# First half of the edges ranked in two parts, count strips of 12, 12, 17 and 20 destinations, gather table stored from two queues

**Trace summary.** How to read it: one execution, slowest core, us unless ns; L and a number is a source line. 1 busy time by engine, 2 the same in 40 slices (tenths; PEclk the granted TensorE clock), 3 DMA queues, 4 the chain that set the end, 5 groups by cost and what they waited for, 6 DMA issues and landing times.

```text
span 3352.9 us, 42476 instructions
## 1 busy us (share of the span) xinstructions
PE 2039.5 (61%) x12094; PEld 1522.0 (45%) x12095; DVE 1628.1 (49%) x3867; ACT 1359.5 (41%) x3336; POOL 2285.8 (68%) x2359
## 2 busy tenths in 40 slices
PE   0027887875858176555655555656666666666657
PEld 0014444433424066555655555535545555555544
DVE  7849999981232242222222222335445454444452
ACT  3237777740121064343543343244343353333322
POOL 0677777777677677777777777377777777777700
PEclk9996566557978555555555555578777786777678
DMA  1000000005911132222222222153333332323271
GB/s 37 1 1 2 2 2 2 2 2 80 164 11 21 28 74 57 52 53 54 53 53 53 53 53 49 35 138 83 77 79 79 79 78 76 78 77 78 64 169 40
DMA packets 182963, 183.42 MB, mean 55 GB/s; under 512 B 78966, under 2 KB 155746, under 8 KB 181987
## 3 DMA queue, kind: packets, MB, share of 16 engines
q1 hardware_dynamic: 107313, 101.77, 14.8%
q0 software_dynamic: 75424, 78.83, 10.2%
HBM read 153.48 MB, written 26.94 MB: 54 GB/s over the span
## 4 chain that ended last, share of the span: by engine, by line
POOL 61%; issue 22%; PE 7%; DVE 5%; DMA 3%; SPq 0%; PEld 0%; ACT 0%; PEldq 0%; DVEq 0%; POOLq 0%; ACTq 0%
POOL adj_again_middle L1413 38%; POOL sorted_edges L260 23%; PE psum L1533 2%; DMA adj_again_middle<-gather_table,gidx_s 2%; PE psum L1569 2%; DVE adj_again_middle L1485 1%; PE psum L1037 1%; DVE runs L393 1%; DMA l_v<-in_L_gnn_beta 1%; PE psum L1034 1%; PE psum L1993 0%; DVE picked L364 0%; DVE rank L402 0%; PEld psum L1569 0%; PE psum L2294 0%
## 5 line engine op out<-in xcount | busy, mean ns | idle before, releaser
L1413 POOL DMA_INDIRECT adj_again_middle<-gather_table,gidx_s x1568 | 1511.0, 964 | 542.3 <-issue 470.0
L260 POOL DMA_INDIRECT sorted_edges<-rec,row_i x784 | 772.9, 986 | 358.3 <-issue 264.7
L1485 DVE TENSOR_TENSOR adj_again_middle<-adj_again_middle,psum 128x256 f32<-128x256 f32 x1176 | 442.9, 418 | 1146.3 <-DMA adj_again_middle<-gather_table,gidx_s 837.6
L1533 PE MATMUL psum<-rel_parts,oh_t 128*128 128x96 bf16 (+1 forms) x4704 | 567.7, 289 | 705.1 <-DVE adj_again_middle L1485 558.1
L1453 ACT ACTIVATE adj_again_middle<-cst,lo_s 128x125 f32<-128x125 f32 x1664 | 527.1, 388 | 1074.2 <-PE psum L1569 1070.2
L1533 PEld LDWEIGHTS psum<-rel_parts,oh_t 128*128 128x128 bf16 x4704 | 417.1, 127 | 826.0 <-issue 579.5
L1569 PE MATMUL psum<-adj_again_middle,oh_s 128*125 x3328 | 741.9, 382 | 23.8 <-issue 18.0
L1569 PEld LDWEIGHTS psum<-adj_again_middle,oh_s 128*125 128x125 f32 x3328 | 662.9, 288 | 51.7 <-issue 44.2
L651 PE MATMUL psum<-oh_dst,oh_src 128*125 128x500 bf16 x784 | 408.7, 595 | 99.5 <-DVE oh_dst L607 81.5
L1457 ACT ACTIVATE oh_s<-adj_again_middle,cst 128x500 f32<-128x500 f32 x416 | 296.1, 712 | 13.6
L651 PEld LDWEIGHTS psum<-oh_dst,oh_src 128*125 128x125 bf16 x784 | 147.7, 188 | 291.6 <-issue 182.1
(11 more groups left out here) (374 smaller groups left out, 1085.1 us busy)
## 6 DMA issues: line engine op xcount, KB each, us to landing
tb<-sorted_types SPq DMA_DIRECT2D x392, 128.0 KB, 3.2
adj_again_middle<-gather_table,gidx_s POOLq DMA_INDIRECT x1568, 2.6
adj_saved<-adj SPq DMA_DIRECT2D x6, 2734.4 KB
sorted_edges<-rec,row_i POOLq DMA_INDIRECT x784
adj_again_middle<-adj_saved SPq DMA_DIRECT2D x3, 2734.4 KB
adj_again_last<-adj_saved SPq DMA_DIRECT2D x2, 2734.4 KB
adj_again_first<-adj_saved SPq DMA_DIRECT2D x1, 2734.4 KB
gather_table<-scaled SPq DMA_DIRECT2D x12, 224.0 KB
```

What stands on the lines that cost most here:

```text
L260: nc.gpsimd.indirect_dma_start(rec_d[c // HC], bass.IndirectOffsetOnAxis(ap=row_i[:, c:c + 1], axis=0), rec[:, c, :], None).then_inc(sent. ...
L1413: nc.gpsimd.indirect_dma_start(gx[g % DEEP][:, k, :], None, table_d[d], bass.IndirectOffsetOnAxis(ap=gidx_s[:, t:t + 1], axis=0),).then_in ...
L1485: mul = v.tensor_tensor(part_prod[:, u * SUB:(u + 1) * SUB, s, :].rearrange("p g (a f) -> p g a f", a=2), rows[:, :, s * d // 2:(s + 1) * ...
L1533: mm = nc.tensor.matmul(ps_rel[:, k * RS:k * RS + W], oh_t[g % (AHEAD + 1)][:, (u * SUB + k) * P:(u * SUB + k + 1) * P], rel_parts[:, s, : ...
```

**Old kernel.**

- time, median of 3 (lowest to highest): 3353.07 us (3350.88 to 3358.08)
- the profiled execution's own time: 3354.74 us
- its span in the profile: 3352.9 us
- mean granted TensorE clock, share of full: 0.677
- busy: PE / DVE / ACT / POOL: 61% / 49% / 41% / 68%
- chain that ended last, by engine: POOL 61%, issue 22%, PE 7%, DVE 5%, DMA 3%
- of it on the gathers (L1413) / on the record sends (L260): 38% / 23%

**Reference program.**

```python
src, dst = sorted_by_dst(randint(3125), 3125 * uniform() ** 2)     # 100,000 edges
x = layernorm(x + L0_gcn(x, src, dst))                # two A-normalised products, log_softmax
x = layernorm(x + L1(x, src, dst))                    # segment_sum(x[src], dst), then an MLP
def comp_layer(x, rel, ...):                          # run twice, 64 -> 128 -> 64 features
    for half in (first 50,000 edges, last 50,000 edges):
        row, col = src[half], dst[half]
        m = ccorr(x[col], rel[edge_type[half]]) @ W_half * norm[:, None]
        res_half = segment_sum(m, row)                # norm from the counts of row in this half
    out = (res_in + res_out + ccorr(x, loop_rel) @ w_loop) / 3 + bias
    return tanh(batchnorm(out))
x = layernorm(x + L2(comp_layer, comp_layer))
x = layernorm(x + L3(x, src, dst))                    # segment_sum(h[src], dst), Linear, BN, elu, + x
```

**Patch.** Three things. The ranks of the first half are made for columns 0 to 195 and then for 196 to 391, with the 0/1 rows and counts also made in two parts; each part is announced by itself, so that GpSimd's first send waits for the first 196 columns alone. In the count, the strips are 12 destinations wide in the first two quarters of the pairs, 17 in the third and 20 in the last; in the first quarter two pairs share a base and one addition; and 28 of the 196 one-hot matrices of sources are made by VectorE instead of ScalarE. The gather table's second half is stored from ScalarE's queue, the first from SyncE's. Further up, the constants gain the columns `by_quad` (1 for the first quarter's rows) and `window_of` (the strip's width).

```diff
+QUARTER_PAIRS = PAIRS // 4
+WINDOWS = (12, 12, 17, WIN)
+VECTOR_QUADS = frozenset(range(3, NQ, 7))
 RUNS = 3
+RANK_PARTS = ((0, 0, HC // 2), (0, HC // 2, HC), (1, 0, HC))
+RANKED_AT = [h * HC + first for h, first, _ in RANK_PARTS]
...
+assert RANKED_AT[1] <= LAST and FIRST_SENT <= RANKED_AT[1]
...
+def pair_window(n):
+    return WINDOWS[n // QUARTER_PAIRS]
+UNITS = [(n, n + 1) for n in range(0, QUARTER_PAIRS, 2)] + [(n,) for n in range(QUARTER_PAIRS, PAIRS)]
+UNIT_OF = {n: u for u, pairs in enumerate(UNITS) for n in pairs}
...
                 for c in range(first, past):
+                    if c in RANKED_AT:
+                        pool.wait_ge(ranked.sem, RANKED_AT.index(c) + 1)
                     if c % HC == 0:
-                        pool.wait_ge(ranked.sem, c // HC + 1)
                         pool.wait_ge(store.sem, store.base)
...
-                    for k in range(BLOCKS):
-                        v.tensor_scalar(picked[:, 0, k, :], key[:, 0:HC], kvals[:, k:k + 1], 0.0, ALU.is_equal, ALU.add,
-                                        accum_out=cnt[:, 0, k:k + 1]).then_inc(picked_in[0].sem, 1)
+                    for of, (_, first, past) in zip((cnt_first[:], cnt[:, 0, :]), RANK_PARTS):
+                        for k in range(BLOCKS):
+                            v.tensor_scalar(picked[:, 0, k, first:past], key[:, first:past], kvals[:, k:k + 1], 0.0, ALU.is_equal, ALU.add,
+                                            accum_out=of[:, k:k + 1]).then_inc(picked_in[0].sem, 1)
+                    dve.wait_ge(picked_in[0].sem, 2 * BLOCKS)
+                    v.tensor_tensor(cnt[:, 0, :], cnt[:, 0, :], cnt_first[:], ALU.add).then_inc(picked_in[0].sem, 1)
...
-                    for h in range(2):
-                        at = slice(h * HC, (h + 1) * HC)
-                        bases(h)
-                        dve.wait_ge(picked_in[h].sem, BLOCKS)
-                        done = 2 * BLOCKS * h
+                    for part_, (h, first, past) in enumerate(RANK_PARTS):
+                        n = past - first
+                        at = slice(h * HC + first, h * HC + past)
+                        if first == 0:
+                            bases(h)
+                            dve.wait_ge(picked_in[h].sem, BLOCKS if h else 2 * BLOCKS + 1)
+                        else:
+                            link(v.tensor_tensor(base[:, h, :], base[:, h, :], cnt_first[:], ALU.add))
+                        done = 2 * BLOCKS * part_
 
                         def scan(k):
                             if k >= RUNS:
                                 dve.wait_ge(ranking.sem, done + 2 * (k - RUNS) + 3)
-                            v.tensor_tensor_scan(runs[:, k % RUNS, :], picked[:, h, k, :], src_f[:, at], base[:, h, k:k + 1],
+                            v.tensor_tensor_scan(runs[:, k % RUNS, 0:n], picked[:, h, k, first:past], src_f[:, at], base[:, h, k:k + 1],
                                                  ALU.add, ALU.bypass).then_inc(ranking.sem, 1)
...
-                            v.copy_predicated(rank[:, at], picked[:, h, k, :].bitcast(I32), runs[:, k % RUNS, :]).then_inc(ranking.sem, 1)
+                            v.copy_predicated(rank[:, at], picked[:, h, k, first:past].bitcast(I32), runs[:, k % RUNS, 0:n]).then_inc(ranking.sem, 1)
...
+                    link(v.tensor_reduce(quad_first[:], pair_base[:, 0, :], AX.X, ALU.min))
+                    link(v.tensor_scalar(past_it[:, 0, :], pair_base[:, 0, :], quad_first[:], by_quad, ALU.subtract, ALU.mult))
+                    link(v.tensor_tensor(pair_base[:, 0, :], pair_base[:, 0, :], past_it[:, 0, :], ALU.subtract))
                     link(v.tensor_tensor(past_it[:], ends[:, 1, :, :], pair_base[:], ALU.subtract))
+                    link(v.tensor_tensor(past_it[:], past_it[:], window_of.rearrange("p (h a) -> p h a", a=1).to_broadcast([QUADS, 2, 2]),
+                                         ALU.is_ge))
                     link(v.tensor_reduce(too_wide[:], past_it[:], AX.XY, ALU.max))
-                    link(v.tensor_scalar(too_wide[:], too_wide[:], float(WIN), None, ALU.is_ge))
...
+                    mine = [q for q in range(NQ) if q not in VECTOR_QUADS]
...
+                    def add_unit(u, bases):
+
+                        first, last = UNITS[u][0], UNITS[u][-1]
+                        wide_ = pair_window(first)
+                        dve.wait_ge(counted.sem, batches(last + 1))
+                        if u >= 1:
+                            dve.wait_ge(added.sem, u)
+                        to = adj_by_node[:, :, bass.ds(bases[first % AT_ONCE], wide_)]
+                        v.tensor_tensor(to, to, psum[0:LO, pair_bank(u):pair_bank(u) + wide_ * BLOCKS].rearrange("p (n s) -> p s n", s=BLOCKS),
+                                        ALU.add).then_inc(added.sem, 1)
+
+                    def make_sources(q):
+
+                        if q >= SRC_RING:
+                            dve.wait_ge(counted.sem, batches(2 * (q - SRC_RING) + 2))
+                        v.tensor_tensor(oh_src[q % SRC_RING][:],
+                                        iota[:, 0:LO].rearrange("p (a l) -> p a l", a=1).to_broadcast([P, QUAD, LO]),
+                                        nat_lo[:, q * QUAD:(q + 1) * QUAD].rearrange("p (t a) -> p t a", a=1).to_broadcast([P, QUAD, LO]),
+                                        ALU.is_equal).then_inc(src_made_here.sem, 1)
+
+                    units_added = 0
+                    for n in range(PAIRS + 1):
...
+                            if n % 2 == 0 and n // 2 in VECTOR_QUADS:
+                                make_sources(n // 2)
                             if n >= DST_RING:
                                 dve.wait_ge(counted.sem, batches(n - DST_RING + 1))
                             for k in range(2):
-                                ins = v.tensor_scalar(oh_dst[n % DST_RING][:, k, :], iota16[:],
+                                ins = v.tensor_scalar(oh_dst[n % DST_RING][:, k, 0:pair_window(n) * BLOCKS],
+                                                      iota16[:, 0:pair_window(n) * BLOCKS],
                                                       nat_key[:, 2 * n + k:2 * n + k + 1], None, ALU.is_equal)
                             ins.then_inc(dst_made.sem, 1)
-                        if n >= PAST:
-                            u = n - PAST
-                            if u % AT_ONCE == 0:
-                                bases = load_bases(u)
-                            dve.wait_ge(counted.sem, batches(u + 1))
-                            if u >= 1:
-                                dve.wait_ge(added.sem, u)
-                            to = adj_by_node[:, :, bass.ds(bases[u % AT_ONCE], WIN)]
-                            v.tensor_tensor(to, to, psum[0:LO, pair_bank(u):pair_bank(u) + WC].rearrange("p (n s) -> p s n", s=BLOCKS),
-                                            ALU.add).then_inc(added.sem, 1)
-
-                    dve.wait_ge(added.sem, PAIRS)
+                        while units_added < len(UNITS) and (n == PAIRS or UNITS[units_added][-1] <= n - PAST):
+                            if UNITS[units_added][0] % AT_ONCE == 0:
+                                bases = load_bases(UNITS[units_added][0])
+                            add_unit(units_added, bases)
+                            units_added += 1
+
+                    dve.wait_ge(added.sem, len(UNITS))
...
-                            pe.wait_ge(src_made.sem, q + 1)
-                        if n >= BANKS_USED:
-                            pe.wait_ge(added.sem, n - BANKS_USED + 1)
+                            if q in VECTOR_QUADS:
+                                pe.wait_ge(src_made_here.sem, sum(k <= q for k in VECTOR_QUADS))
+                            else:
+                                pe.wait_ge(src_made.sem, sum(k not in VECTOR_QUADS for k in range(q + 1)))
+                        unit = UNIT_OF[n]
+                        begins, ends_ = n == UNITS[unit][0], n == UNITS[unit][-1]
+                        if begins and unit >= BANKS_USED:
+                            pe.wait_ge(added.sem, unit - BANKS_USED + 1)
                         pe.wait_ge(dst_made.sem, n + 1)
+                        wc = pair_window(n) * BLOCKS
                         for k in range(2):
                             of = oh_src[q % SRC_RING][:, first + k, :]
-                            nc.tensor.matmul(psum[0:LO, pair_bank(n):pair_bank(n) + WC], of, oh_dst[n % DST_RING][:, k, :],
-                                             start=(k == 0), stop=(k == 1), skip_group_check=True)
+                            nc.tensor.matmul(psum[0:LO, pair_bank(unit):pair_bank(unit) + wc], of, oh_dst[n % DST_RING][:, k, 0:wc],
+                                             start=(begins and k == 0), stop=(ends_ and k == 1), skip_group_check=True)
...
+                    def store_half(eng, c, hf):
+
+                        first, w, blocks = chunk(c)
```

(46 more changed lines are left out.)

**Effect.** Change in run time: -0.53%.

The changed kernel takes 3334.69 us (median of 5, 3332.11 to 3340.48) against 3351.55 us (3350.14 to 3358.08) for the kernel before on the same chips: ratio 0.9947, 95% interval 0.9935 to 0.9958, so by this ratio 17.8 us less (14 to 22); the two medians differ by 16.9. The profiled executions have spans of 3334.3 and 3352.9 us.

What follows compares the result with a forecast made beforehand. The prediction took GpSimd's queue of sends to bound the kernel where the change acts, with the count off that path. From 3353.1 us, 12.4 (earlier start) less, 1 (ranking beside sends) more and 4.5 (stores) less gave 3337, 8 in 10 between 3328 and 3346.

Steps and rivals of the forecast that it cites:

- The start of the sends: Ahead of GpSimd's first send at 94.05 us: ranking half the columns first starts the sends about 12.4 us earlier.
- Ranking 196 columns: Ranking before the first send: 35.4 us for 25 blocks, estimated 21 us on half the columns.
- the split 0/1 rows: 0/1 rows ahead of the ranking: 13.64 us before, estimated 17.6 us in two parts, with an addition behind.
- The step that failed: GpSimd's sends, 94.05 to 1131.28 us: no long wait between; count off that path, its savings only widen VectorE's 53.51 us idle.
- The cost of VectorE's work beside the sends: Beside GpSimd's sends: more of them run beside VectorE's ranking, put at 1 us lost.
- the strongest way to no gain at all: Denser VectorE work stretches each of 784 sends by 0.02 us, giving back 16 us: 3353 us; within 0.2% had 0.06.
- The second queue for the gather table's stores: Second table: half of 28 stores on another queue, issues end within some 1.5 us of VectorE, 4.5 us less.
- The sum: Whole kernel: 3353.1 - 12.4 + 1 - 4.5 = 3337 us; faster by over 0.2% had 0.91.

**Why the prediction was right in sum, and where it was not.**

The main cause of the measured 17.8 us is the earlier first send. GpSimd's 784 record sends are one queue, which after its first send waits for no other engine; that first send waited for the ranks of 392 columns and now waits for 196. The first send starts at 80.05 us instead of 94.05. With the two-part ranking alone the kernel took 0.9966 of the time before (11.4 us less, 7 to 16); with the same ranking but the first send held until both parts were ranked it took 1.0021 (7 us more). The second cause is a pause: GpSimd stops for some 3 us after every 113 sends, and the shorter count moved the store of `adj`, a bulk transfer that had stretched one of these pauses to 11.3 us, out of its way: with the count's part alone the kernel took 8.7 us less.

- The start of the sends was put 12.4 us earlier and came 14.0 us earlier. Ranking 196 columns took 20.0 us (21 estimated) and the split 0/1 rows 17.0 us (17.6 estimated). This term held.
- The step that failed: that the sends have no long wait between the first and the last, and that the shorter count, being off their path, only widens VectorE's idle time. It did widen it, from 53.5 to 148.2 us, but with the count's part alone the kernel took 0.9974 of the time before, 8.7 us less (5 to 12). The count decides when `adj` is stored to DRAM. Before, GpSimd's pause after 565 sends fell into that store (806 to 912 us) and lasted 11.3 us, while each of the other five was 3.0 to 3.5. After, the store lies between two pauses, and each is 3.0 to 4.2. Moving the store alone in the old kernel, behind the pause, made the pause 3.0 us and the time 0.9969 of before (10.4 us less, 6 to 14). So the place of the store is shown to be worth that much without any change of the count. That the count's part gains by the same means is borne out by its profile (pauses 10.1 us shorter in sum, sends 6.9 us longer), and is not shown by itself: at its first gather only 3.2 of the 8.7 us can be seen. The reverse, the store moved onto the pause in the changed kernel, lengthened the pause to only 6.9 us, with 4 us of time within overlapping intervals. The packets of the store's queue took 74.9% of the 16 DMA engines' span in that pause and 111.5% in the one of 11.3 us (packets overlap, so it can pass 100%): the traffic it met was thinner.
- The cost of VectorE's work beside the sends was put at 1 us, for the ranking alone; over the whole stream it is 9.7 us, 0.012 us a send, over half of the 0.02 that the prediction named as the strongest way to no gain at all. With the ranking alone the 784 sends are busy 778.1 us instead of 772.9, with the count alone 779.8, and 774.4 and 775.2 in two kernels that leave both as they were, so some 2 us are scatter. While VectorE ranks pieces of 196 columns a send follows the last by 1.58 us, with 392 columns by 1.40, and by 1.26 when VectorE is idle. Twelve sends run beside the second piece of 196 columns, which makes some 4 us of it. The Trainium skill's page "SBUF — State Buffer", section "SBUF: two separate sides", says that VectorE, while it runs an operation in a mode that uses both of its ports, locks GpSimd out of the SBUF port pair that the two share, so that GpSimd can't write the descriptors of its DMAs. The slower sends agree with it in direction only; no run here tells whether the running sums and predicated copies of the ranking take that lock.
- The second queue for the gather table's stores was to give 4.5 us and gave 1.2 in the profile (8.0 to 6.85 us from VectorE's last row to the first gather); with it alone the kernel took 0.9998 of the time before, nothing that can be told. This term was mis-sized: SyncE's queue looked like the limit, 28 issues in 14.3 us one after another. Two queues took 11.8 us for 14 each: an issue went from 0.51 to 0.84 us. What is shared sits behind the queues. In the 16 us around these stores the DMA engines are busy 78% (40.1% on one queue, 37.9% on the other), and with one queue they were as busy already. The queues in 16 us of the kernel before (2170 to 2186), kind: packets, MB, share of 16 engines:

```profile
q1 hardware_dynamic: 6656, 3.20, 79.1%
```

  That makes the moving of 3.2 MB the likely limit in both. The Trainium skill's page "Perfetto Trace Analysis", section "DMA Instruction — HWDGE (DVE, Sync)", has another: the block that makes descriptors is locked for one sequencer at a time. The slower issues agree with either; the 79.1% of the single queue, which has no other queue to share that block with, speak for the moving.
- The sum came out at 3337 us against 3334.69 measured because errors cancel, which is luck. Up to the first gather: 14.0 (start) + 8.9 (pauses) - 9.7 (longer sends) = 13.2, where the profiles have 13.1 and the prediction had 11.4.
- The rest of the 18.6 us between the two profiles lies behind it: 1.6 us lost in the first gather pass; 1.5 us won from that pass's last gather to the second pass's first, of which the stores explain 1.2; 3.9 us won in the second gather pass and 1.8 behind it. The code of both passes and of what follows is the same. Over all kernels of this study the second pass took 995.8 to 1002.1 us, which is put down to scatter and not explained. So up to the second pass, where the changed code ends, this profile shows 13.0 us, and the prediction had 15.9. The three parts measured singly add up to 20.8 us, 3 more than the change, within the intervals.

**What to carry to other kernels.**

Where one queue is the chain from near its first instruction to the end of a stage, start it on the first piece of its input: splitting the work ahead of it cost 3.4 us and won 14. An engine with long idle time is off the chain but not without effect: a stage that ends sooner moves its bulk transfers, and these can meet or miss the pauses of the queue that is the chain. And before a transfer is put on a second queue, look whether the DMA engines behind the first are busy already: here they were, at 79% with one queue and 78% with two.

**What was not expected of the hardware.**

GpSimd's queue of 784 record sends, each an indirect DMA, pauses every 148 us or so, in all eight kernels after every 113th send and not at the same time (the pause after 565 sends ends at 847.0 with the first send at 94.0, and at 859.0 with the first send at 105.1). A pause takes 3.0 to 4.4 us as a rule and 11.3 to 11.9 us in four kernels where it fell into a store that kept the DMA engines full; in a fifth, where it met a lull of the store, it took 6.9. The 1568 indirect DMAs of the two gather passes, from the same engine, have no such pause: in all eight kernels none of them waits over 0.32 us within a pass. GpSimd's waits in the first pass of the changed kernel (1131 to 2118 us), us in total, times, longest us:

```profile
POOL adj_again_middle L1474 <- issue: 238.3, 782, 0.3
```

The queues in the kernel before, between 835 and 847 us, kind: packets, MB, share of 16 engines:

```profile
q1 hardware_dynamic: 2126, 2.10, 111.5%
q0 software_dynamic: 179, 0.01, 2.1%
q8 instruction: 1, 0.02, 0.6%
```

One packet of 0.02 MB on an instruction queue lands in the pause. The Trainium skill's page "Runtime: NRT & Kernel Launch", section "Instruction fetch mechanics", says that each sequencer refills its instruction memory in blocks of 16 KiB by a DMA of its own, and that this is mostly hidden. The packet's size agrees. But the traces speak against the refill as the pause's cause. In the changed kernel no packet of an instruction queue starts within any of its five pauses of 3.0 us (its first, of 4.2 us, has one), and none within 18 us of the one from 680.5 to 683.5; and the gathers, twice as many DMAs as the sends, do not pause. The queues there, 660 to 703 us:

```profile
q1 hardware_dynamic: 6129, 2.41, 27.7%
q0 software_dynamic: 800, 0.03, 1.5%
```

What the runs show is that the pause comes with the count of sends and grows with the traffic that it meets. What the engine waits for in it is open.
